# Attention and feed-forward of a transformer block, interleaved head group by head group

## The chip, the cores and the metric

One Trainium2 chip, 8 cores, each with its own 2 of the 16 sequences; the cores don't exchange anything. The metric is the time in device microseconds of the slowest core. The engines are TensorE (PE), VectorE (DVE), ScalarE (ACT) and GpSimd (POOL); SyncE (SP) issues most transfers.

## What is computed

For x of 16 x 512 x 128 in float32, with xn its layer norm:

```python
x = x + attention(xn) + moe(xn)
# attention: 16 heads of 8, scores / sqrt(8) + alibi, causal, softmax, output projection
# moe: scores = sigmoid(xn @ gate_w.T); of 4 groups of 8 experts the best 2, of those the best 8 experts,
#      weights normalised, times 2.5; every expert: (silu(xn @ wg.T) * (xn @ wu.T)) @ wd.T
#      plus a shared expert of twice the width
```

All 32 experts are computed for every token and multiplied by a weight that is zero for those not chosen.

## The kernel before, in words

A core has two batches (sequences) of 512 tokens. The feed-forward part is cut into *units*: 17 per batch (the shared expert and 16 pairs of experts), 34 in all. `project_unit` (L967) makes six 512-column matmuls, three passes (high and low parts of a split float32) each for gate and up, into the four banks of `quad`. ACT's `gate` (L466) applies Silu into a slot of `hidden` (a ring of 17), DVE's `hide` (L737) multiplies it by up, POOL's `weigh` (L376) by the routing weights, spread over the partitions by transfers (`spread_weights`, L299), and `down` (L994) adds the unit's down projection, a plain float32 matmul, into `ffn_ps`. A unit takes its `quad` banks when Silu and multiplication of the unit two before are done.

Routing is DVE's: `score_experts` to `weigh_experts` (L665 to L735), twelve pieces of small operations per batch, most of them on two inputs in SBUF. It begins with ACT's `gate_tanh` (L458) and ends with a transpose (`transpose_weights`, L957).

Attention goes by 8 head groups (2 batches x 4 groups of 4 heads). Keys and queries are projected (`project_qk`, L1008), scaled and rounded by ACT (`round_qk`, L495), split by POOL (`split_qk`, L386), and laid out by transfers as rows (`fill_rows`, L310). For each group four masked copies of k and four of q, one for each head, are made (`k_apart`, `q_apart`), so that one matmul of 512 columns does four heads at once. They are double-buffered and lie in the memory of `gate_up`, whose weights are by then no longer needed. A first pass finds each row's maximum (`maxima`, L1026, ten matmuls in five rounds, each reduced by DVE's `maximum`, L772, from two banks), which is transposed (`turn_maxima`, L1043), moved by ACT in four small copies (`move_maxima`, L481) and enters the scores as rows of q. The second pass is `scores` (L1048, ten matmuls), `exponentials` on ACT (L552), `clear_diagonal` on POOL (L430), `multiply` with the values (L1061, four steps kb 0 to 3), `move_sums` and `turn_sums`, and DVE's `divide` (L805).

The order is written by hand on each engine. From `schedule` (L77) the 34 units come first; downs begin at unit 16, one to three between units, and trail behind the last. Both batches' routing, projections and the maxima of group 0 hang on unit numbers (L223 to L233). Then, from about 104 us, follow the head groups one after another (L1175): in the scores of group n stand the maxima of group n + 1, and in the scores of the last group four banks are used instead of two (`bank`, L253). `misc_ps` takes all transposes, `score_pair` projections and scores, `sums_ps` both the downs' and the attention's sums. ACT thus applies Silu in one phase and Exp in the other.

Of the kernel before, what the change touches and what calls it, by code (L numbers as in the profile page):

```python
# [17 lines left out]
F32 = mybir.dt.float32  # L19
# [5 lines left out]
P = 128  # L25
# [19 lines left out]
LAG, END_LAG = 15, 2  # L45
HIDDEN_RING = 17
DOWN_LAG = 3
# [23 lines left out]
SCORED = [TILES, 2 * TILES - 1, 3 * TILES - 3, 4 * TILES - 6]  # L71
# [5 lines left out]
def schedule():  # L77

    steps, weighed = [], 0
    for k in range(ALL_UNITS):  # L80
        count = min(2, max(k - END_LAG - weighed, 0)) if k > LAG else 0
        if weighed < UNITS + DOWN_LAG < weighed + count:

            count = 1
        steps.append((k, list(range(weighed, weighed + count))))
        weighed += count
    return steps + [(None, list(range(weighed, ALL_UNITS)))]


def routed_before(k):  # L90

    return k // UNITS * PAIRS + max(k % UNITS - 1, 0)


def program(nc, dram):
    with ExitStack() as outer:
# [14 lines left out]
        bo, bq, bk = held("bo", [D, 1]), held("bq", [D, 1]), held("bk", [D, 1])  # L111
        wqk_raw = held("wqk_raw", [D, 2, D])
        wqk_hi, wqk_lo = held("wqk_hi", [D, 2, D], F32R), held("wqk_lo", [D, 2, D], F32R)
        wv, wo, bv = held("wv", [D, D]), held("wo", [D, D]), held("bv", [P, D])
# [4 lines left out]
        passing = held("passing", [P, S])  # L119
        xn, qk_full, ffn_t = passing[:, :].rearrange("p (t d) -> p t d", t=TILES), passing, passing  # L120
# [6 lines left out]
        gate_up = held("gate_up", [P, PER, WIDE], F32R)  # L127
# [3 lines left out]
        UNITS_APART = S // P  # L131

        hidden = held("hidden", [P, HIDDEN_RING, S])
        weights = hidden[:, 0:TILES * PER, :].rearrange("p (n j) s -> p n j s", n=TILES)


        with ExitStack() as inner:
            def early(name, shape, dt=F32):
                return inner.enter_context(nc.sbuf_tensor(name, shape, dt))

            wd = early("wd", [P, WIDE])
            raw = early("raw", [P, 2 * WIDE])
            kq_split = early("kq_split", [P, 4, S])
            wt = early("wt", [TILES * E, B, P])
            gate_w, gate_b = early("gate_w", [P, E]), early("gate_b", [P, E])
            stats, mean_var = early("stats", [P, TILES, 6]), early("mean_var", [P, TILES, 2])
            var_eps, rstd = early("var_eps", [P, TILES]), early("rstd", [P, TILES])
            th, choice = early("th", [P, ALL_TILES, E]), early("choice", [P, ALL_TILES, E])
            in_groups, taken = early("in_groups", [P, ALL_TILES, E]), early("taken", [P, ALL_TILES, E])
            w_row = early("w_row", [P, ALL_TILES, E])  # L150
            TG = TILES * N_GROUP
            hi1, lo1 = early("hi1", [P, TG, 4]), early("lo1", [P, TG, 4])
            hi2, lo2a = early("hi2", [P, TG, 2]), early("lo2a", [P, TG, 2])
            lo2b, lo2 = early("lo2b", [P, TG, 2]), early("lo2", [P, TG, 2])
            hi3, lo3a = early("hi3", [P, TG]), early("lo3a", [P, TG])
            lo3b, lo3 = early("lo3b", [P, TG]), early("lo3", [P, TG])
            group_score = early("group_score", [P, TILES, N_GROUP])
            beats = [early(f"beats{d}", [P, TILES, N_GROUP + d]) for d in (1, 2, 3)]
            net = [early(f"net{d}", [P, TILES, N_GROUP]) for d in (1, 2, 3)]
            group_on = early("group_on", [P, TILES, N_GROUP])  # L160
            top8 = early("top8", [P, TILES, TOP_K])
# [1159 lines left out]
```

## Time and profile before

| what | us |
|---|---|
| median of 3 runs | 198.28 (198.15 to 198.65) |
| the profiled run, its own time | 196.72 |
| its span, first to last instruction of the slowest core | 195.0 |
| spans of the eight cores | 192.7 to 195.0 |
| granted TensorE clock of the cores | 0.973 to 0.998 |
| PE, DVE, ACT, POOL busy | 176.7, 128.7, 103.5, 111.6 |

All durations come from the profiled run, core 0. Its time is 1.72 us more than its span and 1.56 us less than the median. In a timeline a row merges what an engine did in a run (xN), its first number is the start and its second the length; matmuls overlap, so the distance from one start to the next says what a matmul costs PE, not its length. The bracket tells the idle time before and who ended it. Down projections are recorded as two instructions each.

### The profile page before, as it was taken

What the parts mean: (1) busy time and instruction counts of PE and PEld (TensorE: products, weight loads), DVE (VectorE), ACT (ScalarE), POOL (GpSimd) and SP (SyncE); (2) the same over time, 40 slices, a digit from 0 to 9 for tenths busy, and PEclk for the clock granted to TensorE, in tenths of its full rate; (3) what the DMA queues carried; (4) which work ended last, traced back from release to release, by engine and by line L of the source; (5) the groups of instructions that cost most, each with busy time, mean ns of one, the idle gap of its engine ahead of it and who ended that gap; (6) DMA issues with size and microseconds to landing.
All of it is one profiled execution on the core that took longest, in us unless ns stands there. A gap on an engine that the chain in (4) does not pass through costs nothing.

```text
span 195.0 us, 2726 instructions; the slowest of 8 cores (192.7 to 195.0 us)
## 1 busy us (share of the span) xinstructions
PE 176.7 (91%) x872; PEld 107.8 (55%) x872; DVE 128.7 (66%) x263; ACT 103.5 (53%) x203; POOL 111.6 (57%) x117
## 2 busy tenths in 40 slices
PE   5795878997999979999999999999998999998993
PEld 2274545864775646666666554646464557462442
DVE  1439999998533385354585299798888887885202
ACT  2385434563123241312355358787877876877860
POOL 3649411028942999972556717869695949534200
PEclk9998799999999999999999999999999999999999
DMA  4899500079989257992000003031301201000001
GB/s 116 213 300 219 169 2 0 30 208 235 235 201 241 69 174 197 211 219 62 0 0 3 0 0 73 10 63 21 74 6 37 49 0 54 5 0 0 0 3 54
DMA packets 11750, 17.32 MB, mean 89 GB/s; under 512 B 1976, under 2 KB 5432, under 8 KB 11576
## 3 DMA queue, kind: packets, MB, share of 16 engines
q1 hardware_dynamic: 11688, 16.63, 34.5%
q0 software_dynamic: 48, 0.52, 1.2%
q8 instruction: 7, 0.11, 0.2%
q14 instruction: 7, 0.06, 0.1%
HBM read 13.35 MB, written 0.66 MB: 72 GB/s over the span
## 4 chain that ended last, share of the span: by engine, by line
PE 63%; DVE 19%; ACT 7%; issue 4%; DMA 3%; SPq 2%; DVEq 0%; ACTq 0%
PE sums_ps L1006 14%; PE score_pair L1056 10%; DVE gate_up L763 7%; PE sums_ps L1083 6%; PE quad L1035 5%; PE quad L939 5%; PE quad L941 5%; PE quad L940 5%; ACT kq_rows L485 3%; DMA raw<-in_wu 3%; PE quad L1024 3%; PE misc_ps L935 2%; ACT hidden L562 2%; DVE hidden L741 2%; PE score_pair L1035 1%
## 5 line engine op out<-in xcount | busy, mean ns | idle before, releaser
L562 ACT ACTIVATE hidden<-score_pair 128x512 f32<-128x512 f32 x76 | 43.7, 597 | 18.8 <-PE score_pair L1056 16.6
L384 POOL TENSOR_TENSOR hidden<-hidden,raw 128x512 f32<-128x512 f32 x32 | 40.9, 1304 | 13.1 <-DVE hidden L741 10.6
L471 ACT ACTIVATE hidden<-quad 128x512 f32<-128x512 f32 x34 | 20.4, 600 | 50.5 <-PE quad L941 50.4
L741 DVE TENSOR_TENSOR hidden<-quad,hidden 128x512 f32<-128x512 f32 x34 | 23.3, 689 | 27.2 <-PE quad L941 23.9
L939 PE MATMUL quad<-xt_hi,gate_up 128*128 128x512 f32 x66 | 34.4, 521 | 6.0 <-DVE hidden L741 6.0
L786 DVE TENSOR_REDUCE parts<-quad 128x4 f32<-128x1024 f32 x28 | 33.9, 1222 | 8.0 <-PE quad L1035 7.7
L410 POOL TENSOR_TENSOR gate_up<-kq_rows,const 128x512 fp32r<-128x512 f32 x31 | 33.5, 1097 | 3.2 <-ACT kq_rows L485 3.2
L1056 PE MATMUL score_pair<-gate_up,kq_rows 120*128 120x512 f32 (+1 forms) x76 | 31.9, 452 | 3.0 <-DVE gate_up L763 2.7
L1006 PE MATMUL sums_ps<-hidden,wd 128*128 128x512 f32 x68 | 32.8, 592 | 0.0
L434 POOL TENSOR_SCALAR_AFFINE_SELECT hidden<-hidden 128x512 f32<-128x512 f32 x28 | 17.8, 634 | 21.7 <-ACT hidden L562 21.7
L941 PE MATMUL quad<-xt_lo,gate_up 128*128 128x512 f32 x66 | 26.6, 403 | 0.0
L940 PE MATMUL quad<-xt_hi,gate_up 128*128 128x512 f32 x66 | 26.5, 402 | 0.0
L1035 PE MATMUL quad<-gate_up,kq_rows 120*128 120x512 f32 x70 | 23.9, 409 | 0.1
L1056 PEld LDWEIGHTS score_pair<-gate_up,kq_rows 120*128 120x128 f32 (+1 forms) x76 | 13.9, 190 | 16.4 <-ACT hidden L562 6.8
L1083 PE MATMUL sums_ps<-hidden,values 128*32 128x256 f32 (+3 forms) x240 | 21.4, 437 | 0.4 <-ACT hidden L562 0.4
L763 DVE TENSOR_SCALAR gate_up<-kq_rows,const 128x512 fp32r<-128x512 f32 x22 | 19.5, 927 | 2.9 <-ACT kq_rows L485 2.5
L939 PEld LDWEIGHTS quad<-xt_hi,gate_up 128*128 128x128 f32 x66 | 12.7, 193 | 15.5 <-DVE hidden L741 9.3
L1006 PEld LDWEIGHTS sums_ps<-hidden,wd 128*128 128x128 f32 x68 | 12.6, 189 | 7.5 <-issue 4.9
L940 PEld LDWEIGHTS quad<-xt_hi,gate_up 128*128 128x128 f32 x66 | 12.8, 194 | 5.8 <-issue 4.1
L1035 PEld LDWEIGHTS quad<-gate_up,kq_rows 120*128 120x128 f32 x70 | 13.2, 190 | 3.3 <-issue 1.0
L374 POOL TENSOR_TENSOR gate_up<-raw,gate_up 128x512 fp32r<-128x512 f32 (+2 forms) x10 | 10.9, 1114 | 6.4 <-ACT gate_up L450 6.4
L941 PEld LDWEIGHTS quad<-xt_lo,gate_up 128*128 128x128 f32 x66 | 12.7, 192 | 3.0
(138 smaller groups left out, 200.7 us busy)
## 6 DMA issues: line engine op xcount, KB each, us to landing
raw<-wt_rows SPq DMA_DIRECT2D x32, 256.0 KB, 5.0
kq_rows<-kq_split SPq DMA_DIRECT2D x24, 128.0 KB, 3.1
wd<-in_wd SPq DMA_DIRECT2D x1, 1088.0 KB, 12.9
raw<-in_wg SPq DMA_DIRECT2D x3, 256.0 KB, 6.7
raw<-in_wu SPq DMA_DIRECT2D x3, 256.0 KB, 7.9
x_rows<-in_x SPq DMA_DIRECT2D x2, 256.0 KB, 4.8
kq_rows<-in_fixed POOLq DMA_DIRECT2D x1, 512.0 KB, 10.8
out<-result SPq DMA_DIRECT2D x1, 256.0 KB, 2.3
```

What stands on the lines that cost most here:

```text
L384: pool.tensor_tensor(slot, slot, spread[:, c % SPREAD_RING, r % CHUNK, :], ALU.mult).then_inc(weighted, 1)
L410: pool.tensor_tensor(out[n % 2][:, j, :], rows[n % GROUPS].bitcast(F32), mask, ALU.mult).then_inc(done, 1)
L562: act.activation(weights[:, kb, :, qb * P:(qb + 1) * P], bank("score", n, p).rearrange("p (j q) -> p j q", j=PER), ACT.Exp).then_inc(score ...
L763: V.tensor_scalar(out[n % 2][:, j, :], rows[n % GROUPS].bitcast(F32), const[:, own + j:own + j + 1], None, ALU.mult).then_inc(done, 1)
L786: V.tensor_reduce(out[:, (4, 5, 3, None, 2)[r], :], ps.rearrange("p i (j k) -> p j i k", j=PER), AX.XY, ALU.max, negate=True).then_inc(don ...
L939: pe.matmul(out, lhs[0], rhs[0], start=True, stop=False)
L940: pe.matmul(out, lhs[1], rhs[0], start=False, stop=False)
L941: return pe.matmul(out, lhs[0], rhs[1], start=False, stop=True)
L1006: pe.matmul(ffn_ps[:, :], wd[:, tile(u)], hidden[:, k % HIDDEN_RING, :], start=u == 0, stop=u == UNITS - 1).then_inc(summed, 1)
L1035: last = pe.matmul(out.rearrange("p (j k) -> p j k", j=PER), q_rows[g][0:ROWS, tile(qb)], k_apart[n % 2][0:ROWS, :, tile(kb)], start=True, ...
L1056: last = pe.matmul(out.rearrange("p (j q) -> p j q", j=PER), k_rows[n % GROUPS][rows, tile(kb)], q_apart[n % 2][rows, :, tile(qb)], start= ...
L1083: last = pe.matmul(out[32 * j:32 * j + 32, (first - start) * P:(end - start) * P], values[:, b, at:at + 32], weights[:, kb, j, first * P:e ...
```

## The change

The head groups are spread over the feed-forward part. After a prologue of 17 units (all of batch 0) with the maxima of group 0 between units 9 and 13, parts A and F alternate: A(n) is the scores of group n with the maxima of group n + 1 and, by `A_DOWNS`, two downs from the third group on and three from the sixth; F(n) turns the maxima, does the last multiplication, up to five units of batch 1 (`F_UNITS`) and downs (`F_DOWNS`). F(0) holds instead batch 1's input transpose, logits, k, q and values. Since the gate and up weights are needed until F(4), `k_apart` and `q_apart` get memory of their own and one buffer each. Batch 1's routing stands between the units of F(1) to F(3), a piece behind each.

Of the banks, `ffn_ps` gets its own, and projections, transposes and scores take turns in two (`x_ps`), in one written order with the last group's scores too. The split of k and q goes from POOL to DVE, the masked copies of k of group 0 from DVE to ACT and of group 1 from ACT to POOL, those of q of group 0 from DVE alone to DVE, ACT and POOL as for the other groups. The results are added up in `x_rows`. Transfers: small constants are merged, wqk and the biases go ahead of weight chunk 1, batch 1's x last, wd behind the k and q rows of batch 0; those of batch 1 are sent group by group. Routing tiles hold one batch.

The core of the diff:

```diff
-LAG, END_LAG = 15, 2
-DOWN_LAG = 3
...
+PROLOGUE = UNITS
+F_UNITS = [0, 4, 4, 4, 5, 0, 0]
+F_DOWNS = [1, 4, 2, 2, 2, 5, 3]
+A_DOWNS = [0, 0, 2, 2, 2, 3, 3, 3]
+A_WEIGHED = [0, 4, 9, 14, 17, 25, 31, 34]
+F_WEIGHED = [0, 7, 11, 16, 21, 28, 34]
...
+KQ_AFTER, LOGITS_AFTER, VALUES_AFTER = (1, 2), 3, 6
+MAXIMA_AFTER, MAX_TURN_AFTER = (9, 10, 11, 12, 13), 14
+ROUND_W_AFTER, ROUND_MASKS_AFTER = (0, 2, 4), 5
+K_APART_AFTER = (7, 7, 8, 8)
+ROUTING_AFTER = (5, 5, 6, 6, 7, 7, 8, 8, 9, 14, 15, 16)
+ROUTING_PER_PART = 4
...
+def a_order(n):
+    order = ["s0", "m0", "s1", "m1", "s2", "s3", "m2", "s4", "v0", "m3", "s5", "s6", "m4", "v1", "s7", "s8", "v2", "s9"]
+    if n == NG - 1:
+        order = [o for o in order if o[0] != "m" and o != "v2"]
+    for d in range(A_DOWNS[n]):
+        order.insert(order.index(("s3", "s5", "s7")[d] if n < NG - 1 else ("s1", "s3", "s5")[d]) + 1, "d%d" % d)
+    if n == NG - 1:
+        order.insert(order.index("s7"), "ffn1")
+    if n in (0, 4):
+        order.insert(order.index("s4"), "wt%d" % (n // GROUPS))
+    if n == 5:
+        order.insert(order.index("s3"), "ffn0")
+    if n and n % GROUPS == 0:
+        order.insert(order.index("s5"), "heads")
+        order.insert(order.index("s7"), "project")
+    return order
+def f_order(n):
+    units, downs = len(UNITS_IN[n]), len(DOWNS_F[n])
+    if n == 0:
+        return ["d0", "turn_max", "xt", "logits", "v3", "kq0", "kq1", "values", "turn_sums"]
+    if not units:
+        return ["d0", "turn_max", "d1", "v3", "d2", "turn_sums"] + ["d%d" % i for i in range(3, downs)]
+    order = ["d0", "turn_max", "u0", "v3", "u1", "d1", "u2", "turn_sums"]
+    for i in range(3, units):
+        order += ["d%d" % (i - 1), "u%d" % i] if i - 1 < downs else ["u%d" % i]
+    return order + ["d%d" % i for i in range(units - 1, downs)]
...
-        k_apart = [gate_up[:, :, n * S:(n + 1) * S] for n in range(2)]
-        q_apart = [gate_up[:, :, n * S:(n + 1) * S] for n in range(2, 4)]
+        k_apart, q_apart = held("k_apart", [P, PER, S], F32R), held("q_apart", [P, PER, S], F32R)
...
+        x_pair = outer.enter_context(nc.psum_tensor("x_pair", [P, 2, S], F32))
+        ffn_ps = outer.enter_context(nc.psum_tensor("ffn_ps", [P, S], F32))
...
+            def between(n):
+                k_set_apart(n + 1, (0, 1))
+                q_set_apart(n)
+                k_set_apart(n + 1, (2, 3))
...
+            for n in range(NG):
+                weighing = list(WEIGHED_A[n])
+                for kb in range(TILES):
+                    if n < NG - 1:
+                        clear_diagonal(n, kb)
+                    for w in weighing[:(2, 2, 1, len(weighing))[kb]]:
+                        weigh(weighing.pop(0))
+                if n < NG - 1:
+                    between(n + 1)
+                    for w in WEIGHED_F[n]:
+                        weigh(w)
...
+                for o in f_order(n):
+                    if o == "turn_max":
+                        move_maxima(n + 1)
+                        q_set_apart(n + 1)
+                    elif o[0] == "u":
+                        gate(UNITS_IN[n][int(o[1:])])
+                    elif o == "v3":
+                        move_sums(n)
+                    elif o == "xt":
+                        copy_inputs(1)
+                    elif o == "logits":
+                        gate_tanh(1)
+                    elif o in ("kq0", "kq1"):
+                        round_qk(2 + int(o[2:]))
             half_moves(1)
...
+                order = f_order(n)
+                for o in order:
+                    if o[0] == "u":
+                        hide(UNITS_IN[n][int(o[1:])])
+                        if n <= 3:
+                            for _ in range(ROUTING_PER_PART // len(UNITS_IN[n])):
+                                pieces[routed](1)
+                                routed += 1
+                    elif o == "xt":
+                        split_inputs(1)
+                    elif o in ("kq0", "kq1"):
+                        split_qk(2 + int(o[2:]))
+                    elif o == "values":
+                        move_values(1)
+                    elif o == "turn_sums":
+                        divide(n)
+                    if o == ("xt" if n == 0 else "u1" if "u1" in order else "turn_max"):
+                        q_set_apart(n + 1)
+            assert routed == len(pieces)
...
+                if n and r == 0:
+                    done = UNITS_IN[n - 2].stop if n >= 2 else PROLOGUE
+                    pe.wait_ge(gate_free, done)
+                    pe.wait_ge(hidden_full, done)
...
+                for o in f_order(n):
+                    if o[0] == "d":
+                        down(DOWNS_F[n][int(o[1:])])
+                    elif o[0] == "u":
+                        project_unit(UNITS_IN[n][int(o[1:])])
+                    elif o == "turn_max":
+                        turn_maxima(n + 1)
+                    elif o == "v3":
+                        multiply(n, 3)
+                    elif o == "turn_sums":
+                        turn_sums(n)
+                    elif o == "xt":
+                        transpose_inputs(1)
+                    elif o == "logits":
+                        logits(1)
+                    elif o in ("kq0", "kq1"):
+                        project_qk(1, int(o[2:]))
+                    elif o == "values":
+                        project_values(1)
```

## Rows read from the trace of the kernel before

**Rows 1.** the page: busy us by engine, busy tenths of 40 slices

```profile
PE 176.7 (91%) x872; PEld 107.8 (55%) x872; DVE 128.7 (66%) x263; ACT 103.5 (53%) x203; POOL 111.6 (57%) x117
...
PE   5795878997999979999999999999998999998993
...
DVE  1439999998533385354585299798888887885202
```

**Rows 2.** PE's timeline, early: start us, us, line, operation, [idle before]

```profile
22.59 0.40 PE L939 MATMUL quad<-xt_hi,gate_up 128*128 128x512 f32 x1
...
24.00 0.39 PE L939 MATMUL quad<-xt_hi,gate_up 128*128 128x512 f32 x1
...
44.99 0.50 PE L939 MATMUL quad<-xt_hi,gate_up 128*128 128x512 f32 x1 [1.56 <-DVE hidden L741]
```

**Rows 3.** PE's timeline, feed-forward with two downs per unit

```profile
61.74 1.88 PE L1006 MATMUL sums_ps<-hidden,wd 128*128 128x512 f32 x4
...
64.86 0.27 PE L960 MATMUL misc_ps<-const,w_row 128*128 128x128 f32 x1
```

**Rows 4.** PE's timeline, one head group of the attention phase

```profile
120.23 0.50 PE L1056 MATMUL score_pair<-gate_up,kq_rows 128*128 128x512 f32 x1 [0.44 <-DVE gate_up L763]
...
121.36 0.42 PE L1083 MATMUL sums_ps<-hidden,values 128*32 128x128 f32 x8
121.72 0.50 PE L1056 MATMUL score_pair<-gate_up,kq_rows 120*128 120x512 f32 x1
...
124.15 0.60 PE L935 MATMUL misc_ps<-const,sums_t 128*128 128x128 f32 x4
124.50 0.70 PE L1056 MATMUL score_pair<-gate_up,kq_rows 120*128 120x512 f32 x2
...
130.16 0.50 PE L1056 MATMUL score_pair<-gate_up,kq_rows 128*128 128x512 f32 x1 [0.44 <-DVE gate_up L763]
```

**Rows 5.** groups by line of DVE, ACT, POOL: busy, mean ns, idle

```profile
L786 DVE TENSOR_REDUCE parts<-quad 128x4 f32<-128x1024 f32 x28 | 33.9, 1222 | 8.0 <-PE quad L1035 7.7 <-PE quad L1024 0.3
...
L562 ACT ACTIVATE hidden<-score_pair 128x512 f32<-128x512 f32 x76 | 43.7, 597 | 18.8 <-PE score_pair L1056 16.6 <-PE score_pair L1024 1.2
...
L384 POOL TENSOR_TENSOR hidden<-hidden,raw 128x512 f32<-128x512 f32 x32 | 40.9, 1304 | 13.1 <-DVE hidden L741 10.6 <-DMA raw<-wt_rows 2.5
L410 POOL TENSOR_TENSOR gate_up<-kq_rows,const 128x512 fp32r<-128x512 f32 x31 | 33.5, 1097 | 3.2 <-ACT kq_rows L485 3.2
```

**Rows 6.** PE's timeline, the last group's first score

```profile
181.09 0.50 PE L1056 MATMUL score_pair<-gate_up,kq_rows 128*128 128x512 f32 x1 [0.44 <-DVE gate_up L763]
```

**Rows 7.** ACT's timeline: first table load, copies of the maxima

```profile
11.20 0.51 ACT L451 CAST gate_up<-raw 128x384 fp32r<-128x384 f32 x1
11.72 1.28 ACT L471 ACT_TABLE_LOAD   x1
13.02 0.60 ACT L471 ACTIVATE hidden<-quad 128x512 f32<-128x512 f32 x1
...
97.62 1.05 ACT L485 CAST kq_rows<-misc_ps 8x128 fp32r<-8x128 f32 x4 [0.21 <-PE misc_ps L1046]
```

**Rows 8.** timelines of DVE and, last row, of POOL

```profile
14.90 1.32 DVE L673 TENSOR_TENSOR hi<-choice 128x64 f32<-128x64 f32 x1
16.15 1.30 DVE L674 TENSOR_TENSOR lo<-choice 128x64 f32<-128x64 f32 x1
...
38.80 0.23 DVE L668 TENSOR_SCALAR th<-th 128x128 f32<-128x128 f32 x1 [0.21 <-ACT th L460]
...
39.38 0.22 DVE L673 TENSOR_TENSOR hi<-choice 128x64 f32<-128x64 f32 x1
...
46.12 1.29 DVE L741 TENSOR_TENSOR hidden<-quad,hidden 128x512 f32<-128x512 f32 x2
...
118.51 1.67 DVE L763 TENSOR_SCALAR gate_up<-kq_rows,const 128x512 fp32r<-128x512 f32 x2
...
14.85 4.99 POOL L374 TENSOR_TENSOR gate_up<-raw,gate_up 128x512 fp32r<-128x512 f32 x4 [1.51 <-ACT gate_up L450]
```

More of the change, by code:

```diff
@@ new lines, in x_uses @@
+def x_uses():
+    uses = [("xt", 0)]
+    for k in range(PROLOGUE):
+        for w in range(2):
+            if k == KQ_AFTER[w]:
+                uses.append(("kq"[w], 0))
+        if k == LOGITS_AFTER:
+            uses.append(("logits", 0))
+        if k == VALUES_AFTER:
+            uses.append(("values", 0))
+    uses.append(("max", 0))
+    for n in range(NG):
+        for o in a_order(n):
+            if o[0] == "s":
+                uses.append(("score", n, int(o[1:])))
+            elif o[:2] == "wt":
+                uses.append(("wt", int(o[2:])))
+            elif o[:3] == "ffn":
+                uses.append(("ffn", int(o[3:])))
+            elif o in ("heads", "project"):
+                uses.append((o, n // GROUPS - 1))
+        if n == NG - 1:
+            break
+        for o in f_order(n):
+            if o == "turn_max":
+                uses.append(("max", n + 1))
+            elif o == "turn_sums":
+                uses.append(("sums", n))
+            elif o in ("kq0", "kq1"):
+                uses.append(("kq"[int(o[2:])], 1))
+            elif o in ("xt", "logits", "values"):
+                uses.append((o, 1))
+    return uses
@@ L133, in program @@
         hidden = held("hidden", [P, HIDDEN_RING, S])
[L134 to L161, printed above, removed]
-            w_sum = early("w_sum", [P, TILES])
-            spare = early("spare", [P, 1])
@@ L397, in _ @@
                 split_w(c)
+            between(0)
             inverse_deviation(1)
[L399 to L410 removed]
@@ L572, in move_sums @@
+                act.activation(weights[kb][:, :, (qb - kb) * P:(qb - kb + 1) * P], x_bank("score", n, p).rearrange("p (j q) -> p j q", j=PER), ACT.Exp).then_inc(freed("score", n, p), 1)
             def move_sums(n):
@@ L606, in _, with move_heads @@
[L606 to L613 removed]
+            def move_heads(b):
+                wait_x_full(act, "heads", b)
+                act.wait_ge(qk_lo_full, 2 * B)
+                act.copy(heads_t, x_bank("heads", b)).then_inc(freed("heads", b), 1)
+            round_w(0)
+            copy_inputs(0)
@@ L1082, in multiply @@
                         at = (kb * HEADS + g * PER + j) * (DH + 1)
-                        last = pe.matmul(out[32 * j:32 * j + 32, (first - start) * P:(end - start) * P], values[:, b, at:at + 32], weights[:, kb, j, first * P:end * P],
+                        last = pe.matmul(out[32 * j:32 * j + 32, (first - start) * P:(end - start) * P], values[:, b, at:at + 32], weights[kb][:, j, (first - kb) * P:(end - kb) * P],
                                          start=kb == 0, stop=kb == end - 1)
```

914 lines of the change are left out of this document (404 added, 510 removed).

## The prediction

> **What bounds the kernel now.** I read the page first, for which engine is full: TensorE (PE) is busy in 91% of the span, VectorE (DVE) in 66%, and the slices show two regimes with a weak start: DVE full and PE at 7 or 8 tenths up to about 45 us, then PE at 9 with DVE light, then, with attention, PE at 9 and DVE at 8 [rows 1]. "Busy" hides how fast PE goes, so I next took issue pitches from its timeline. Six matmuls of one feed-forward unit go from 22.59 to 24.00, so a unit costs 1.41 us [rows 2]; two down projections and a unit go from 61.74 to 64.86, 3.12 us, so a down costs (3.12 - 1.41)/2 = 0.86 us [rows 3]. Waits like the 1.56 us ahead of 44.99 end with DVE's multiplication [rows 2]: PE is late there because DVE is. From 120.23 to 130.16 one head group takes 9.93 us, in which PE waits 0.44 once [rows 4]. So from 48 us on the old order already keeps PE nearly full: all that an interleaving could win there is about a microsecond per head group and some of the early waits.
>
> **The change, part by part.** I cut the new order, which is written out by hand, into the prologue, eight A parts (scores of a group, maxima of the next) and seven F parts between them, and lay PE's work and the longest chain of each side by side.
>
> *A parts.* One group's 9.93 us, less the wait of 0.44, the last multiplication (121.36 to 121.72, 0.36) and the turn of the sums (124.15 to 124.50, 0.35), which move to F, is 8.8 [rows 4]. DVE has only five maxima there, 5 x 1.22 = 6.1 us [rows 5], and ScalarE (ACT) ten exponentials of 0.60, so PE sets the pace. A0: 8.8 and 0.4 for the layer norm of batch 1, which stands in DVE's queue between maxima. A1: 8.8. A2 and A3: plus two downs, 10.5 each. A4: plus some 1.3 for the heads' turn and projection, 11.8. A5: three downs and the feed-forward's turn, 11.75. A6: 11.4. Together 74.0. The downs themselves cost what they cost before; placed between scores they cover no wait that the rows show in an A part, so I give them no gain. The last part and the end took 195.0 - 181.09 = 13.9 us [rows 6]; less 0.75 for what moves to F, plus three downs and a turn (2.95), is 16.1. The two score banks in place of four I cost at nothing, since the three downs lie between those scores.
>
> *F parts with units (F1 to F4).* PE's own work is 9.8 us in F1 (4 units, 4 downs, last multiplication, turns), 8.1 in F2 and F3, 9.5 in F4 (5 units). But the chain is longer. Clock from PE's last score: down to 0.9, turn of the maxima, ACT's four small copies (1.05 [rows 7]) to 2.3, ACT's masked copy of q 0.7 to 3.0. Then Silu comes after Exp: a table load, 1.28 [rows 7], which wasn't there before, to 4.3; Silu 0.6 to 4.9; DVE's first multiplication, 0.6 at the pitch of two in a row (1.29 for both, at 46.12), to 5.5 [rows 8]. DVE has stood still until then and now has a queue: three more multiplications 1.8, its two masked copies of q (1.67 at 118.51 [rows 8]), the division 0.55, and in F1 to F3 three of four routing pieces ahead of the last multiplication (1.55, 2.4, 1.7 us unhindered). So the last multiplication ends at 11.1, 11.9 and 11.2. The first maxima of the next A part write the same banks and wait for it. In F4, without routing, it waits for PE's fifth unit and ends at 11.2.
>
> Then there is GpSimd (POOL). At 14.90 and 16.15 DVE's tiny operations on two SBUF inputs take 1.32 and 1.30 us, each until one of POOL's 1.25 us operations (4.99 for four) ends; the first one's twin at 39.38 takes 0.22 with POOL idle [rows 8]. In the new order POOL works from about 1.4 to 9 or 10 in each F part: four masked copies of k and one of q (1.1 each), then two or three weightings (1.3 each) [rows 5]. The routing of batch 1 now meets that: F1 has 7 such operations ahead of the last multiplication, F2 10, F3 2. Laid against POOL's queue, full blocking gives ends at 13.9, 15.2 and 13.1. Bounds: nothing, or 2.8, 3.3 and 1.9. The blocking rows are of other POOL lines, and where POOL stands is uncertain, so I take half: F1 12.5, F2 13.6, F3 12.2, F4 11.2, 49.5 in all, 14.0 over PE's work.
>
> *F0.* PE has 5.2 us (input turn, logits, k, q and values of batch 1), but each waits for the one before through ACT: copies to 3.0, two input copies to 4.1, logits to 5.0, Tanh and sums, then scaling and rounding for k and for q, 1.3 each, DVE's splits, the values' bank free at about 10. I take 10.0, 4.8 over. Tanh's table is open: none or one load of 1.28, the latter 11.3. I take none, since the first Tanh of before follows the one load at 11.72 without another [rows 7]. *F5, F6.* No units. F5 waits for POOL's four masked copies of k, now single-buffered, so they start only when the group's maxima are done: 6.3 against 5.6. F6 waits for q: 4.1 against 3.4. The seven F parts: 10.0 + 49.5 + 6.3 + 4.1 = 69.9, of which PE's own is 49.7.
>
> *Prologue.* 17 units, no downs (spread weights come later), and group 0's maxima between units 9 and 13. PE's work from unit 0 at 9.6 is 24 + 1.4 (k, q) + 0.9 (logits) + 0.9 (values) + 3.3 (maxima) = 30.5, to 40. DVE has more: from about 20 on thirteen multiplications (7.8), a routing like the one from 38.80 on, some 7.5 us unhindered [rows 8], five maxima that now must each end before the next starts (5.9), q 1.7, values, splits 1.9: 24.8, to 45, and waits on PE and the ACT chain behind it. I take 48.0 for the first score (44 to 50). ACT takes over four masked copies of k, POOL those of group 1, and DVE the split of k and q (4 x 0.69) from POOL: already in these sums. A bank of its own for the downs' sums, separate tiles for the attention weights and results added up in place of x only free memory and take waits away that PE's rows don't show; the two X banks now carry what three did, and F0 above is where that bites. On SP's queue the small loads are merged, the x of batch 1 stands last, wd behind the k and q rows; weights of chunk 1 start 0.5 us earlier (0 to 1 us gained, taken as nothing, as DVE sets the pace behind it). SP sends the spread weights for batch 1 only in A4 and waits there for its own write; F4's weighting comes 10 us later, so nothing.
>
> **Sum.** 48.0 + 74.0 + 69.9 + 16.1 = 208.0 us of span against 195.0. With the 1.7 us around the span (196.72 - 195.0) that is 209.7 against 196.72. The median shown, 198.28, lies 1.6 above the profiled run, so I predict 211.3.
>
> The trace has the table load at 1.28 us with the next operation straight behind and the one before straight ahead (11.20 to 11.72) [rows 7]. The Trainium skill (ScalarE: Activation LUTs, "What ACT_TABLE_LOAD costs") adds a drain of 1.38 us per switch; with it the four Silu switches would make the sum 5.5 us longer. No row here shows Tanh behind Exp; its section "Table sets: the hidden batching unit" puts both in one set, by which F0 has no load.
>
> **Rivals.**
> (a) *The F parts run at PE's pace.* If ACT reaches Silu early enough and DVE's queue fits beside four units, the 20.2 us of F waits go: 208.0 - 20.2 = 187.8, 191 as a median. It holds where DVE's last multiplication ends within about half a microsecond of PE's last unit, at 8.1 to 9.8 on the clock above. For it: DVE's total is 129 us in 195 [rows 1], so there is room on average, and POOL and ACT have more. Against it: the table load and ACT's copies stand in series ahead of the first Silu, and DVE is idle just then. The Trainium skill (Perfetto Trace Analysis, "Optimization Strategy") says that a kernel whose fullest engine changes over time may gain from interleaving its regimes. Chance 0.20.
> (b) *Half of it.* The chain holds in F1 to F3 but no blocking (less 4.0), the prologue takes 45 (less 3), F0 8: 199 in span, 202 as a median, down to about 198. Chance 0.12.
> (c) *Full blocking* and a load for Tanh: plus 4.0 and 1.3, 217 as a median. It is inside the forecast's case.
> (d) *The change does nothing much*, waits moved and equal: 0.03. The order is written by hand on every engine, so it can't fail to take place.
>
> **How the numbers follow.** Forecast's case, F parts set by the chain (202 to 219): 0.62, with 0.03 above it. Slower by over 0.3%: 0.62 + 0.03 + 0.12 = 0.77; faster by over 0.3%: 0.20; within 0.3%: 0.03. About 0.3% is what a measurement of this kernel can tell from no change. The range leaves out case (a), (d) and the top: 198 to 219.
>
> **What would show it.** Right: PE waits of 2 to 5 us ahead of the first maxima or scores of A2, A3 and A4, ended by DVE's multiplication or masked copy; nine or ten table loads in place of three; F1 to F3 of 11 to 15 us; DVE's small routing operations of batch 1 at over 1 us; first score at 48. Wrong: F parts of 8 to 10 us, a prologue ending before 44, or A parts that need over 10 us without downs.

## The result and the profile after

The changed kernel takes 243.8 us (four runs, 242.6 to 245.0) against 198.2; the ratio is 1.232, with a 95% interval of 1.221 to 1.242. The forecast was 211.3, in a range of 198 to 219: the direction held, the size did not, and no rival reached this far. In some executions four or two cores run at a granted clock of 0.85; times below are medians over the others.

The page of the changed kernel, busy time by engine and by slice:

```profile
span 240.9 us, 2735 instructions; the slowest of 8 cores (235.8 to 240.9 us)
PE 195.7 (81%) x872; PEld 113.8 (47%) x872; DVE 129.4 (54%) x261; ACT 116.2 (48%) x212; POOL 111.5 (46%) x118
...
PE   6799959765947879969783979679797989798974
...
PEclk9889988998699988979997699958999999999999
```

Against [rows 1] DVE and POOL have the same work, ACT 12.7 us more (table loads, masked copies of k). PE has the same 872 instructions, but is busy 19 us longer. Most of that is the lower clock of the last row: this core's mean is 0.929, and 7% of 240.9 us is an estimated 17. The span is 45.9 us longer, so PE stands idle 27 us more.

I cut the span as the forecast did, at the first score and the first down of each part (where PE waits ahead of an A part's first maxima, the wait counts to the F part before):

| part | forecast | after | +/- |
|---|---|---|---|
| prologue to first score | 48.0 | 51.5 | +3.5 |
| A0 to A6 | 74.0 | 16.9, 11.3, 13.4, 14.1, 16.2, 13.2, 12.8: 97.9 | +23.9 |
| F0 to F6 | 69.9 | 10.6, 13.8, 13.9, 12.2, 11.9, 6.8, 4.1: 73.2 | +3.3 |
| last part and end | 16.1 | 18.3 | +2.2 |
| span | 208.0 | 240.9 | +32.9 |

The loss is in the A parts. PE's timeline, first a row of A0, then the end of A1 and the start of A2:

```profile
58.55 1.93 PE L1151 MATMUL sums_ps<-weights,values 128*32 128x512 f32 x8 [2.82 <-POOL weights L486]
...
85.89 0.85 PE L1151 MATMUL sums_ps<-weights,values 128*32 128x384 f32 x8 [0.24 <-ACT weights L598]
86.68 0.73 PE L1126 MATMUL x_pair<-q_apart,kq_rows 128*128 128x512 f32 x2
88.72 1.08 PE L1151 MATMUL sums_ps<-weights,values 128*32 128x256 f32 x8 [1.32 <-POOL weights L486]
...
104.35 0.70 PE L1108 MATMUL quad<-k_apart,kq_rows 120*128 120x512 f32 x2 [2.04 <-DVE hidden L805]
```

L1151 is the multiplication with the values. The step kb 2 comes directly behind its last score (86.68, two of them), so PE waits until ACT has taken the exponential and POOL has cleared the diagonal. Such waits ahead of a multiplication come to 10.3 us in the seven A parts (2.82 and 1.24 in A0, 0.24 and 1.32 in A1, 1.30 in A2, 1.31 in A3, 0.69 in each of the others). In the kernel before, nothing of that kind shows in a group [rows 4]. Most of the rest of the 23.9 goes with the clock. The windows of A0 to A6 (length, busy time of the engines, granted clock, DMA share, GB/s):

```profile
51.50:68.36 16.86, 12.51 (x50) 6.26 (x51) 9.97 (x26) 5.31 (x10) 2.88 (x4) 0.80 0.51 118
79.00:90.33 11.33, 9.77 (x49) 5.04 (x49) 6.70 (x10) 5.05 (x9) 5.65 (x6) 0.93 0.33 81
104.12:117.50 13.38, 11.85 (x51) 6.20 (x52) 8.64 (x13) 4.72 (x9) 4.40 (x5) 0.87 0.31 74
131.37:145.48 14.11, 12.57 (x52) 6.95 (x52) 6.99 (x12) 4.58 (x9) 5.63 (x6) 0.82 0.00 1
157.67:173.84 16.17, 14.70 (x65) 8.66 (x65) 8.35 (x13) 5.90 (x11) 3.25 (x4) 0.81 0.33 78
185.73:198.97 13.24, 11.75 (x57) 6.16 (x58) 7.24 (x9) 6.58 (x11) 6.86 (x7) 1.00 0.36 96
205.72:218.50 12.78, 11.19 (x53) 5.77 (x54) 6.55 (x8) 4.87 (x9) 9.46 (x10) 1.00 0.26 62
```

Where the clock stays at 1.00 (A5, A6) the part is 1.4 to 1.5 us over the forecast, in A1 2.5, in A2 to A4 2.9 to 4.4 and in A0 7.7. Each length times what its clock lacks of 1.00 adds up to 11.5 us, an estimate from these rows. In A0 and A2 to A4 the clock fell to its lower level, 1.2 GHz, after PE had waited (2.04 ahead of 104.35, 2.18 and 1.72 ahead of A3 and A4, 2.82 in A0). A0's wait is on POOL, whose queue stood in front of something else:

```profile
56.76 1.04 POOL L443 TENSOR_TENSOR rstd<-var_eps,const 128x4 f32<-128x4 f32 x1 [5.99 <-DVE var_eps L703]
57.77 1.22 POOL L486 TENSOR_SCALAR_AFFINE_SELECT weights<-weights 128x512 f32<-128x512 f32 x2
```

Two diagonals were due when POOL got to them at 57.77; it had waited 5.99 us for batch 1's variance, which stands in DVE's queue behind two maxima. In the F parts the chain is as forecast. ACT's timeline, first F0's input copy and Tanh, then F1; below it DVE's in F2:

```profile
71.84 0.59 ACT L526 COPY xt_raw<-x_pair 128x512 f32<-128x512 f32 x1
73.62 0.28 ACT L533 ACTIVATE th<-x_pair 128x128 f32<-128x128 f32 x1 [1.19 <-PE x_pair L1015]
...
93.51 0.72 ACT L575 ACTIVATE q_apart<-kq_rows,const 128x512 fp32r<-128x512 f32 x1
94.25 1.28 ACT L544 ACT_TABLE_LOAD   x1
95.55 0.60 ACT L544 ACTIVATE hidden<-quad 128x512 f32<-128x512 f32 x1
```

```profile
122.49 0.69 DVE L805 TENSOR_TENSOR hidden<-quad,hidden 128x512 f32<-128x512 f32 x1 [6.82 <-ACT hidden L544]
123.10 3.44 DVE L755 TENSOR_TENSOR beats<-group_score 128x12 f32<-128x12 f32 x3
126.58 0.69 DVE L805 TENSOR_TENSOR hidden<-quad,hidden 128x512 f32<-128x512 f32 x1
```

The load stands between the masked copy of q and the first Silu, DVE had been idle for 6.82 us, and then three small operations take 3.44 us. Tanh in F0 needs no load.

### The profile page after: what moved, and what is told of

It reads as the page before. It is cut to its first block, busy times and chain, and to the rows that moved or that the text cites. A ratio compares the mean times of both kernels' runs of the same rounds, so it can differ in the third digit from the quotient of the medians.

```text
span 240.9 us, 2735 instructions; the slowest of 8 cores (235.8 to 240.9 us)
## 1 busy us (share of the span) xinstructions
PE 195.7 (81%) x872; PEld 113.8 (47%) x872; DVE 129.4 (54%) x261; ACT 116.2 (48%) x212; POOL 111.5 (46%) x118
## 4 chain that ended last, share of the span: by engine, by line
PE 47%; DVE 21%; ACT 13%; issue 12%; POOL 4%; DMA 1%; ACTq 0%; DVEq 0%; POOLq 0%
PE ffn_ps L1066 8%; PE quad L1108 8%; PE sums_ps L1151 8%; PE x_pair L1126 8%; DVE hidden L805 5%; ACT weights L598 3%; PE quad L1084 3%; ACT kq_rows L560 2%; DVE parts L852 2%; ACT hidden L544 2%; POOL weights L486 2%; ACT L544 2%; DVE q_apart L841 2%; DMA x_rows<-in_x 1%; DVE beats L755 1%
## 5 line engine op out<-in xcount | busy, mean ns | idle before, releaser
L598 ACT ACTIVATE weights<-x_pair 128x512 f32<-128x512 f32 x80 | 46.3, 597 | 69.1 <-PE x_pair L1126 65.1
L486 POOL TENSOR_SCALAR_AFFINE_SELECT weights<-weights 128x512 f32<-128x512 f32 x28 | 17.8, 637 | 77.0 <-ACT weights L598 77.0
L1126 PE MATMUL x_pair<-q_apart,kq_rows 120*128 120x512 f32 (+1 forms) x80 | 39.2, 519 | 7.2 <-DVE q_apart L841 4.7
L464 POOL TENSOR_TENSOR k_apart<-kq_rows,const 128x512 fp32r<-128x512 f32 x28 | 29.3, 1069 | 18.9 <-PE x_pair L1084 18.9
L1066 PE MATMUL ffn_ps<-hidden,wd 128*128 128x512 f32 x68 | 38.0, 647 | 0.0
L1108 PE MATMUL quad<-k_apart,kq_rows 120*128 120x512 f32 x70 | 31.1, 513 | 7.6 <-DVE hidden L805 6.9
L1151 PE MATMUL sums_ps<-weights,values 128*32 128x256 f32 (+3 forms) x240 | 23.4, 462 | 12.0 <-POOL weights L486 8.0
L1126 PEld LDWEIGHTS x_pair<-q_apart,kq_rows 120*128 120x128 f32 (+1 forms) x80 | 16.2, 206 | 24.9 <-issue 11.0
L1108 PEld LDWEIGHTS quad<-k_apart,kq_rows 120*128 120x128 f32 x70 | 14.7, 221 | 23.7 <-issue 16.7
L999 PEld LDWEIGHTS quad<-xt_hi,gate_up 128*128 128x128 f32 x66 | 13.1, 199 | 11.3 <-DVE hidden L805 4.6
L841 DVE TENSOR_SCALAR q_apart<-kq_rows,const 128x512 fp32r<-128x512 f32 x16 | 12.8, 843 | 8.7 <-ACT kq_rows L560 8.6
L1151 PEld LDWEIGHTS sums_ps<-weights,values 128*32 128x32 f32 x240 | 5.0, 111 | 24.9 <-ACT weights L598 16.2
L1066 PEld LDWEIGHTS ffn_ps<-hidden,wd 128*128 128x128 f32 x68 | 13.5, 206 | 3.5 <-issue 1.4
```

Of the source, the lines that this page charges most:

```text
L464: pool.tensor_tensor(out[:, j, :], rows.bitcast(F32), mask, ALU.mult).then_inc(done, 1)
L598: act.activation(weights[kb][:, :, (qb - kb) * P:(qb - kb + 1) * P], x_bank("score", n, p).rearrange("p (j q) -> p j q", j=PER), ACT.Exp). ...
L999: pe.matmul(out, lhs[0], rhs[0], start=True, stop=False)
L1066: pe.matmul(ffn_ps[:, :], wd[:, tile(u)], hidden[:, k % HIDDEN_RING, :], start=u == 0, stop=u == UNITS - 1).then_inc(summed, 1)
L1108: last = pe.matmul(out.rearrange("p (j k) -> p j k", j=PER), q_rows[g][0:ROWS, tile(qb)], k_apart[0:ROWS, :, tile(kb)], start=True, stop=q ...
L1126: last = pe.matmul(out.rearrange("p (j q) -> p j q", j=PER), k_rows[n % GROUPS][rows, tile(kb)], q_apart[rows, :, tile(qb)], start=True, s ...
```

## The experiments

Edits are to the changed kernel unless another is named.

**1. Later multiplications** (`e1_late_v`): kb 0, 1 and 2 roughly where the kernel before had them.

```diff
-    order = [... "s4", "v0", "m3", "s5", "s6", "m4", "v1", "s7", "s8", "v2", "s9"]
+    order = [... "s4", "m3", "s5", "s6", "v0", "m4", "s7", "s8", "v1", "s9"]
-    order = ["d0", "turn_max", "u0", "v3", "u1", ...]
+    order = ["d0", "turn_max", "u0", "v2", "v3", "u1", ...]
```

> In A(0) to A(6) the multiplications stand about one round later: kb 0 after score 6, kb 1 after score 8, kb 2 in the F part, ahead of kb 3. Theory 1 (the A parts are long because the multiplications stand too close behind their scores and wait for the exponential and POOL's cleared diagonal): the waits of 0.7 to 1.3 us ahead of kb 2 and of 2.8 in A(0) go, the clock falls less often, and each A part is 1 to 2.5 us shorter, so that the median is 8 to 14 us below the changed kernel's 243.8, at 230 to 236. Rival (the wait only moves, since the scores behind wait for the same exponentials, or the multiplications now stand in F behind the turn of the maxima, where DVE's chain decides): 241 to 246, and the F parts are longer by what the A parts lose.

Measured 226.2 us, 17.7 less than the changed kernel and more than the 8 to 14 that I expected. The A parts come to 79.4 in place of 97.9, and the F parts are 1.1 longer. Of the 10.3 us of waits ahead of multiplications 1.0 is left, in A0. Some 4 us of the 18.5 are kb 2 itself (0.57 in each of seven parts), which now stands in F, where PE waits anyway. The windows of A1 and A2:

```profile
76.19:84.66 8.47, 8.37 (x41) 4.61 (x42) 6.47 (x8) 5.06 (x9) 5.55 (x6) 1.00 0.33 80
98.37:110.66 12.29, 12.06 (x44) 7.10 (x45) 8.25 (x11) 4.71 (x9) 4.29 (x5) 0.75 0.33 80
```

A1 falls from 11.33 to 8.47; in A2, behind the wait that is still ahead of its first maxima (2.05 us), the clock falls all the same. The theory holds; the rival, that the waits only move, falls.

**2. The same edit the other way, in the kernel before** (`r1_before_early`). Nothing is interleaved here. (In the excerpt several calls share a line, and conditions are left out.)

```diff
                 turn_sums(n - 1)
+                multiply(n, 0)
                 scores(n, 5); scores(n, 6)
-                multiply(n, 0); scores(n, 7)
-                maxima(n + 2, 0); turn_maxima(n + 1); scores(n, 8)
+                maxima(n + 2, 0); multiply(n, 1); scores(n, 7)
+                turn_maxima(n + 1); scores(n, 8); multiply(n, 2)
                 maxima(n + 2, 1); scores(n, 9)
-                multiply(n, 1); multiply(n, 2)
```

> This is the kernel before the change, with nothing interleaved; only the multiplications of groups 1 to 6 stand as close behind their scores as in the changed kernel: kb 0 behind score 4, kb 1 behind score 6 and a round of maxima, kb 2 behind score 8. Theory (this closeness, and not the interleaving, costs 1.5 to 3 us per A part: PE waits for the exponential and POOL's cleared diagonal, and then runs at the lower clock): six groups of 11 to 13 us in place of 9.9, the median 9 to 18 us above before, 207 to 216. Rival (in the changed kernel these waits come from POOL's and ACT's other work, such as weighting and one buffer for the masked copies): 198 to 202.

Only groups 1 to 6 are changed. Measured 226.5 us against 198.1: 28.4 us for six groups, well over the 9 to 18 expected, from the place of three multiplications (and of score 7, which now stands behind a round of maxima). PE's timeline of one group:

```profile
147.91 0.64 PE L1083 MATMUL sums_ps<-hidden,values 128*32 128x256 f32 x8 [2.10 <-ACT hidden L562]
...
150.05 1.05 PE L1035 MATMUL quad<-gate_up,kq_rows 120*128 120x512 f32 x2
...
154.13 0.63 PE L1035 MATMUL quad<-gate_up,kq_rows 120*128 120x512 f32 x2
...
158.02 0.85 PE L1083 MATMUL sums_ps<-hidden,values 128*32 128x384 f32 x8 [0.47 <-ACT hidden L562]
...
161.75 0.62 PE L1083 MATMUL sums_ps<-hidden,values 128*32 128x256 f32 x5 [2.11 <-ACT hidden L562]
```

```profile
147.91:161.75 13.84, 11.26 (x61) 6.27 (x61) 8.62 (x13) 7.76 (x17) 7.79 (x10) 0.88 0.14 30
```

A group takes 13.84 us in place of 9.93 [rows 4], 3.9 more. The waits ahead of two multiplications are 2.6, less the 0.44 that the old group had, so 2.1 more; behind the longer one the clock falls (two matmuls of the same form last 1.05 at 150.05 and 0.63 at 154.13), and the remaining 1.8 goes with a mean clock of 0.88 (12% of 13.84 is 1.7). Two more groups take as long; the first takes 15.1, and the one with the output projection 17.4 in place of 11.0.

**3. Filling the waits** (`e2_warm`), in A2 to A4:

```diff
+    if o == "s0" and n in (2, 3, 4): fill(6)   # ident_r x xt_hi into sums_ps
+    if o == "m0" and n in (2, 3, 4): fill(8)
```

> Matmuls whose result nobody uses (6 ahead of score 0, 8 ahead of the first maxima) fill TensorE's waits in A(2) to A(4). They cost up to 14 x 0.23 = 3.3 us per part where there is no wait to fill. Clock theory (after a wait the granted clock is at its lower level for 3 to 5 us, in which a matmul of 512 columns takes 0.43 in place of 0.23 us): the clock stays up in A(2) to A(4) and these parts fall from 13.4, 14.1 and 16.2 to 12 to 13 each, the median by 3 to 7 us to 237 to 241. Rival (the low clock only covers waits that DVE and POOL set anyhow): no gain, the parts stay as they are or are longer by the filling, 244 to 250.

239.5 us, 4.4 less, although PE does 42 matmuls more. In these three parts:

```profile
103.27:117.00 13.73, 12.43 (x61) 6.90 (x60) 8.96 (x21) 6.46 (x10) 4.40 (x5) 1.00 0.42 105
129.91:144.19 14.28, 12.97 (x61) 7.49 (x60) 7.84 (x15) 6.45 (x10) 5.65 (x6) 0.95 0.00 0
154.42:169.83 15.41, 14.18 (x73) 8.47 (x74) 10.18 (x18) 7.32 (x12) 3.25 (x4) 1.00 0.32 75
```

The clock holds at 0.95 to 1.00 where it was 0.81 to 0.87. The A parts alone don't shrink, though I had expected 12 to 13 us each, since the filling now stands in them. F1 to A4 together go from 83.5 to 78.3. So idle time can cost twice, as itself and in the clock of what follows.

**4. Silu replaced by Tanh** (`e5_one_table`); the feed-forward values are others.

> Silu is replaced by Tanh (so the feed-forward values are others), which as this trace shows needs no table load beside Exp. The loads around F(1) to F(4) go, eight of 1.28 us. If the load stands in the chain that sets the F parts as forecast, each of F(1) to F(4) is 1.3 us shorter, and the load ahead of the A part's exponentials gives up to as much: 5 to 9 us, 235 to 239. If the F parts are set by PE or by DVE's routing rather than by that chain: 0 to 3 us, 241 to 244.

238.8 us, 5.0 less, at the edge of the first theory. F2 and F4 are 1.1 and 1.2 shorter, F1 and F3 only 0.4. The load is in the chain, at 0.75 us per F part in place of the 1.28 of the forecast's series; the rest of the gain is in the A parts and the clock (A2 and A3 0.7 and 0.8 shorter).

**5. Downs out of the A parts** (`e7_downs_f`).

```diff
-F_DOWNS = [1, 4, 2, 2, 2, 5, 3]
-A_DOWNS = [0, 0, 2, 2, 2, 3, 3, 3]
+F_DOWNS = [1, 4, 4, 4, 4, 8, 6]
+A_DOWNS = [0, 0, 0, 0, 0, 0, 0, 3]
```

> The downs that stand between scores in A(2) to A(6) go to the F part behind (F_DOWNS 1, 4, 4, 4, 4, 8, 6; A_DOWNS only 3 in the last part). Theory (a down between scores covers no wait; it costs its 0.86 to 1.0 us wherever it stands, as I forecast): A parts shorter by 1.7 to 3 us, F parts longer by the same, 242 to 246. Rival 1 (the downs cover waits for exponentials and hold the clock up): A(2) to A(6) shorten by less than the downs' own time, the F parts grow by all of it, 247 to 254. Rival 2 (the downs in A delay the scores and with them the multiplications; in the F parts they fill waits for DVE): 234 to 240.

242.0 us, 1.9 less, at the lower end of what the theory gave. The profiles show -7.3 in A2 to A6 and +4.1 in F2 to F6; the front, up to the end of F0, is 2.4 longer, but differs by as much between the cores of one kernel.

**6. DVE's copies of q first** (`e3_q_first`).

```diff
-                    if o == ("xt" if n == 0 else "u1" if "u1" in order else "turn_max"):
+                    if o == ("xt" if n == 0 else "turn_max"):
                         q_set_apart(n + 1)
```

> DVE's two masked copies of q stand ahead of the first unit's multiplication in F(1) to F(4) in place of behind the second's. Chain theory (the F parts are set by DVE's queue, whose front is idle until the first Silu, so copies of 0.84 us each taken there are free): the waits of 0.3 to 1.6 us ahead of score 0 and part of the 1.7 to 2.2 us ahead of the first maxima go, each of F(1) to F(4) is 1 to 1.7 us shorter, and with the clock the median is 4 to 9 us lower, 235 to 240. Rival (the q rows come as late as the first Silu, or the wait ahead of the maxima is for PE's own units): 0 to 2 us, 242 to 244.

238.5 us, 5.3 less, as the chain theory has it. On core 5, F1, F2 and F4 are 12.4, 12.9 and 10.7, each 0.9 to 1.4 shorter, and F3 (11.8) 0.4.

**7. Early variance** (`e4_var_early`): `variance(1)` behind unit 10 on DVE, `inverse_deviation(1)` ahead of `between(0)` on POOL.

> Batch 1's variance moves on DVE from behind maxima 1 of A(0) into the prologue, and POOL takes the inverse deviation ahead of group 1's masked copies. Theory (POOL's queue stands for 6 us in the inverse deviation, behind it the diagonals, and kb 0's multiplication of A(0) waits 2.8 us for them, with the clock low afterwards): A(0) falls from 16.9 to 11 to 13, the median by 3.5 to 6 us, to 238 to 240. Rival (A(0) is long because group 1's masked copies of k on POOL are late, which this leaves): A(0) 15 or more, 241 to 244.

240.8 us, 3.0 less. A0 falls from 16.9 (15.8 to 17.9 on the eight cores) to 12.9, as the theory said; F0 is 12.0 in place of 10.6, but reaches 11.9 on one core of the changed kernel too.

**8. Without batch 1's routing** (`e6_no_routing`): only its last operation is left, so batch 1 is weighted by batch 0's choice and its result is another.

> Batch 1's routing is left out but for its last operation, so that batch 1 is weighted by batch 0's choice. Theory (DVE's small operations, slowed by POOL's to 1.3 us, stand ahead of the last multiplications of F(1) to F(3)): F(1) falls from 13.8 to 11, F(2) from 13.9 to 10.5 to 11, F(3) from 12.2 to 11; with the clock after the shorter waits 7 to 11 us in all, 233 to 237. Without the blocking, only the operations' own 5.6 us would go, and part of them: 239 to 241. If PE's or ACT's order sets the F parts: 242 to 244.

233.9 us, 9.9 less, where the operations by themselves are worth 5.6. F1 to F3 become 11.2 each, 6.2 less together, and A1 to A3 are 4.6 shorter.

**9. Edits 1, 6 and 7 together** (`c1_three`).

> The later multiplications (226.2 alone), the q copies first and the early variance together. If the three causes are separate, their gains add up and the median is 226.2 less 4 to 9 and less 0 to 2, since the later multiplication has already taken most of A(0)'s wait: 216 to 222. If they are one wait seen in three places: 224 to 227. For the forecast: with the multiplications out of the way its sum, 211, should be missed only by what the clock and the prologue add.

219.0 us, 24.9 less: the sum of the three alone is 26.0, so they are nearly separate. Two rows of windows show what the clock alone costs. A2 and A3 hold the same work, ten scores, ten matmuls of maxima and two downs, and nothing waits in either:

```profile
97.46:107.04 9.58, 9.35 (x43) 5.29 (x44) 6.77 (x11) 5.08 (x9) 4.28 (x5) 1.00 0.58 147
...
119.59:131.78 12.19, 11.96 (x44) 7.04 (x45) 6.65 (x10) 4.56 (x8) 4.23 (x5) 0.76 0.00 0
```

```profile
119.82 1.19 PE L1109 MATMUL quad<-k_apart,kq_rows 120*128 120x512 f32 x2 [3.55 <-DVE hidden L806]
```

What differs is what came before: ahead of A3 PE had waited 3.55 us for DVE. At a clock of 0.76 the part takes 2.6 us more. The same wait (3.5 to 3.6 us) stands ahead of A3 on all eight cores, and the clock does not fall alike on them: A3 takes 12.0 to 12.2 us at 0.76 or 0.77 on four cores, 11.1 to 11.2 at 0.85 on three, and 9.60 at 1.00 on one. The time follows the clock; what else decides how far it falls stays open.

**10. Routing into DVE's idle time** (`c2_routing_idle`), on top of 9.

```diff
                 split_maxima(n + 1)
+                if 1 <= n <= 3:
+                    for _ in range(ROUTING_PER_PART):
+                        pieces[routed](1)
+                        routed += 1
```

> The three edits together (219.5) and batch 1's routing, four pieces each, directly behind the split of the maxima in A(1) to A(3), where DVE waits for the q rows and the first Silu, in place of between the units. Theory (the routing stands in the chain of F(1) to F(3) where it was; DVE is idle for some 5 us in front of it): F(1) 12.4 to 11, F(2) 12.6 to 10.5, F(3) 11.8 to 10.5 to 11, and some of the clock: 213 to 217. Rival (blocked by POOL, four pieces take 5 us or more and now delay the masked copies of q instead): 218 to 222.

229.7 us, 10.7 more. The theory fell, and so did the rival's size. DVE's and, below, POOL's timeline behind A1:

```profile
85.67 1.09 DVE L736 TENSOR_TENSOR lo<-choice 128x64 f32<-128x64 f32 x1
86.79 0.93 DVE L739 TENSOR_TENSOR hi<-hi 128x32 f32<-128x32 f32 x1
87.64 1.08 DVE L740 TENSOR_TENSOR lo2a<-hi 128x32 f32<-128x32 f32 x1
...
93.06 1.30 DVE L747 TENSOR_TENSOR lo3b<-lo 128x16 f32<-128x16 f32 x1
94.39 0.17 DVE L748 TENSOR_TENSOR lo<-lo3a,lo3b 128x16 f32<-128x16 f32 x1
```

```profile
85.63 2.04 POOL L465 TENSOR_TENSOR k_apart<-kq_rows,const 128x512 fp32r<-128x512 f32 x2
87.63 1.04 POOL L465 TENSOR_TENSOR q_apart<-kq_rows,const 128x512 fp32r<-128x512 f32 x1
88.63 2.04 POOL L465 TENSOR_TENSOR k_apart<-kq_rows,const 128x512 fp32r<-128x512 f32 x2
90.63 3.70 POOL L461 TENSOR_TENSOR hidden<-hidden,raw 128x512 f32<-128x512 f32 x3
```

Operations of 0.2 us take about one of POOL's each, from 85.63 to 94.33 without a gap in its queue, and 0.17 again from 94.39 on. The idle stretch of DVE was the busiest of POOL: blocking is full, and F1 grows from 12.4 to 18.1.

**11. The ends** (`c3_ends`), on top of 10:

```diff
-ROUTING_AFTER = (5, 5, 6, 6, 7, 7, 8, 8, 9, 14, 15, 16)
+ROUTING_AFTER = (5, 5, 6, 6, 7, 7, 8, 8, 14, 14, 15, 16)
+        order = ["s0", "s1", "s2", "s3", "s4", "s5", "s6", "v0", "s7", "s8", "v1", "s9"]   # last part, before its downs
-        order.insert(order.index("s7"), "ffn1")
+        order.insert(order.index("s9"), "ffn1")
```

and DVE's first copies of q ahead of unit 15's multiplication.

> As the run before, and at both ends: in the prologue DVE's copies of q ahead of the second last multiplication and the piece of routing behind unit 9 at unit 14; in the last part kb 0 behind score 6, kb 1 and the turn of the feed-forward behind score 8, as in the kernel before. Theory: first score at 50 to 51 in place of 53, last part 16.5 to 17 in place of 18.3; 3 to 4 us below the run beside it, 210 to 213. Rival (the prologue is bound by DVE's sum and the last part by ACT's exponentials in two banks): under 1 us.

226.3 us, 3.4 less than run 10. The last part is 16.2, as forecast (16.1). For the prologue the theory fell: the first score is 0.7 earlier (51.2 for 51.9), but the first maxima behind it now wait 1.1 us for the multiplication that the copies of q were moved past, and start at 52.8 for 52.6. A0 ends 1.2 earlier, but run 9 shows it 1.4 apart on different cores. In the changed kernel one of the last part's multiplications waits, and now none does (below):

```profile
230.18 0.43 PE L1151 MATMUL sums_ps<-weights,values 128*32 128x128 f32 x8 [1.03 <-ACT weights L598]
```

```profile
212.75 0.64 PE L1152 MATMUL sums_ps<-weights,values 128*32 128x256 f32 x8
...
214.64 0.42 PE L1152 MATMUL sums_ps<-weights,values 128*32 128x128 f32 x8
```

**12. Routing between the maxima of the A parts** (`c4_routing_in_a`), on top of 9 and with the edits of 11.

> The three edits (219.5), the two edits at the ends (about 3 us, as their parts showed: first multiplications of A(0) 1.2 earlier, last part 2.2 shorter), and batch 1's routing one piece behind each of maxima 0 to 3 in A(1) to A(3). If the routing's price is POOL's masked copies beside it (moved in front of the F parts it took 10 us for nine operations of 0.2), it should here cost 0.2 to 0.3 us per operation beside POOL's waits and up to 1.3 beside a weighting; F(1) to F(3) fall to 10.5 to 11.5 each, A(1) to A(3) grow by 0 to 1.5: 210 to 214. If the price is the queue position alone and the maxima are delayed by as much: 215 to 219.

This version gave no time that can be compared with the others. On core 4, F2 and F3 are 10.6 and 9.8, the shortest of all versions. But A1 and A2 grow from 8.5 and 9.6 to 11.1 each, and F1 is 13.2 (12.4 in run 9), of which PE waits 2.83 for DVE ahead of the turn of the maxima. A1 to F3 together are 65.8 against 67.0 in run 9. Much of the cost moved to other places. This stays inconclusive between the two theories.

**13. Run 9 with the downs of run 5** (`c5_three_downs_f`).

> The three edits (219.5) with the twelve downs of A(2) to A(6) in the F parts behind. Without the waits for the multiplications, theory (a down costs its own 0.86 to 1.0 wherever PE is the bound, and is free where DVE's chain is, as in F(2) and F(3)): A(2) to A(6) shorter by 9 to 11 in all, F(2) and F(3) longer by less than the 3.7 of their four downs, so 216 to 220. Rival (the downs between scores give ACT's exponentials the time that they need, and without them the multiplications wait again): 221 to 226.

214.8 us, 4.2 less than run 9 and lower than either theory had it. The windows are A2 and F2:

```profile
96.27:104.78 8.51, 8.12 (x39) 4.44 (x40) 6.73 (x11) 4.95 (x9) 4.30 (x5) 1.00 0.68 170
104.78:117.31 12.53, 10.93 (x55) 6.82 (x53) 9.51 (x24) 7.91 (x14) 8.64 (x9) 1.00 0.15 31
```

```profile
117.54 0.70 PE L1109 MATMUL quad<-k_apart,kq_rows 120*128 120x512 f32 x2 [1.83 <-DVE hidden L806]
```

Without its two downs A2 takes 8.51 in place of 9.58, and F2 with two more of them 12.53 as before (12.55), since PE was waiting there. A3 even falls from 12.19 to 8.52: the wait ahead of it is 1.83 us in place of 3.55 (last row), and on this core the clock stays at 1.00 behind it. On four of the eight cores it still falls, to a mean of 0.82, and A3 takes 9.4.

**14. All that helped** (`c6_all`): run 13 with the edits of 11.

> The three edits and the downs in the F parts (214.8), and the two edits at the ends: the last part 16.2 in place of 18.3, the prologue and A(0) together about 1.2 shorter. If the parts add up: 211 to 212.5. If the chain merely moves: 213 to 215. In either case it stays above the kernel before, since the F parts of this version (76 us for 35 us of their downs and units' own work more than an A part holds) are set by DVE's and ACT's chain and not by the placing.

213.2 us, against 198.9 for the kernel before. That is 1.6 less than run 13 and in the rival's range: the last part gives its 2.2, the front nothing (the prologue is 0.7 shorter in the profile, A0 and F0 together 1.0 longer). 14 us of loss remain.

## Why the forecast was wrong, and where it was right

**The step that failed: "A parts ... 8.8".** It took a group's time from the old order, subtracted what moves to F, and called the rest PE-paced. But the new order also puts each multiplication closer to its scores: kb 0 behind score 4, not 6, kb 1 behind 6, not 9, kb 2 behind 8, not 9. The diff showed it, and no term or rival priced it. It is shown both ways: later multiplications take back 17.7 us, and the same closeness in the kernel before costs 28.4. The last part's 2.2 comes back with the same kind of edit (run 11), which also moves the feed-forward's turn. With the multiplications out of the way and no downs between the scores, A2 and A3 take 8.5 (run 13), with kb 2's 0.57 gone to F: 8.8 was close for the order it was read from. One of the forecast's own signs of being wrong, A parts of over 10 us without downs, came with A0 (16.9) and A1 (11.3).

**A missing term: the clock.** [Rows 1] and the clocks of the kernel before, 0.97 and more, gave PE nearly full speed, and I carried this over into an order for which I had forecast waits of 2 to 5 us ahead of A2 to A4. The waits came (2.04, 2.18 and 1.72 us ahead of the first maxima, ended by DVE's multiplication), and runs 3, 9 and 13 show what the clock behind such waits can cost: up to 2.6 us for an A part. The Trainium skill (Perfetto Trace Analysis, "Optimization Strategy"), cited for rival (a), says that interleaving regimes may gain; in these runs the waits that the handovers brought cost both time and clock, and no version gained.

**F parts.** The chain is as forecast: 73.2 against 69.9. Table load, first Silu and queue stand as described; there are 11 loads where I had said nine or ten. Taking half of POOL's blocking was the choice that missed in F1: 13.8, where full blocking gave 13.9. F2 (13.9 for 13.6) and F3 (12.2 for 12.2) came out near half, so not every small operation met POOL. Run 10 shows that where nearly all do, each costs about one of POOL's operations. The load's share was sized too high (run 4). F0 without a load for Tanh was right.

**Layer norm of batch 1.** Costed at 0.4 in A0; it was POOL's wait for it that counted, ahead of the diagonals: 4.0 us in A0, 3.0 in the median (run 7). I named what was queued behind it on DVE and not what was queued on POOL.

**Prologue.** 51.5 for 48.0, and outside the 44 to 50 that I had allowed. Run 11 only moved the wait from the score to the maxima behind it, both of DVE's queue; which of its operations is dispensable stays open.

**Downs between the scores.** "They cover no wait" missed by a little: at full clock two lengthen A2 by 1.1 us (runs 9 and 13), 0.5 each where I took 0.86. What I did not see is that in F2 and F3 they are free. While the multiplications waited, moving them gave 1.9 us; with these waits gone, 4.2.

**Rivals.** (a) fell: the F parts are set by the chain. (b) fell with it. (c) came true in part, and was too small.

**What stays open.** The 14 us between run 14 and the kernel before were not taken apart further. By the parts, F1 to F4 are still 49.7 us (PE's own 35.5 and six more downs, some 5), which alone is 9 over.

## What to carry to other kernels

Where an order is rewritten, list for each consumer how many instructions stand between it and its producers, before and after: a step moved two places forward turned ten microseconds of hidden latency into waits. Price long waits on TensorE (here 1.7 to 3.6 us) twice, once as themselves and once as slower matmuls that may follow, and put movable work (here the downs) where it already waits. Before giving work to an idle VectorE, look at what GpSimd does just then.

## What the runs showed of the hardware

- After a wait of 3.55 us the same work took 12.19 us at a granted clock of 0.76 in place of 9.58 at 1.00; on other cores, behind the same wait, it took 9.60 at 1.00 or 11.1 at 0.85 (run 9). Groups with waits of 2.6 us ran at 0.88 (run 2).
- Operations of VectorE on two small SBUF inputs take 0.17 to 0.22 us with GpSimd idle ([rows 8], run 10) and mostly 0.9 to 1.3 us with it at work, one for each of its operations. The maxima, one input from PSUM, keep their 1.22 us throughout.
- Exp and Tanh run without a table load between them (73.62). The Trainium skill (ScalarE: Activation LUTs, "Table sets: the hidden batching unit") puts both in one set, and this trace agrees. Silu needs 1.28 us each way, with neighbours directly adjacent (93.51 to 95.55); these rows leave no room for the drain of 1.38 us per switch that the prediction quotes.
